# Attention and routed experts on one core: projections moved between the quads, sums over keys for two quads at a time

**Profile.** The page is one execution under the profiler, slowest core; times in us unless marked ns, Lnnn a source line. Parts: engine busy times, 40 slices in busy tenths (PEclk is TensorE's granted clock), DMA queues, the critical chain, the costliest instruction groups (busy, mean ns, idle before and its releaser), DMA issues.

```text
span 670.7 us, 12312 instructions
## 1 busy us (share of the span) xinstructions
PE 578.8 (86%) x4158; PEld 285.3 (43%) x4158; DVE 480.8 (72%) x1094; ACT 377.7 (56%) x852; POOL 163.5 (24%) x250
## 2 busy tenths in 40 slices
PE   5697799999899999999999998999999505999940
PEld 3344344434344343343333342333332305999940
DVE  6768689888989788989988888889600262555525
ACT  2205547666567656676767665677799322444413
POOL 6613701010350100430000000700000033555545
PEclk9859899999999999999999998999999856999985
DMA  6502322110120101020100000000000012222233
GB/s 174 169 22 73 98 82 66 38 51 16 37 83 21 33 6 47 6 80 2 51 2 20 0 2 1 30 6 0 1 2 1 1 47 55 66 64 67 61 109 103
DMA packets 35209, 30.08 MB, mean 45 GB/s; under 512 B 4370, under 2 KB 32988, under 8 KB 35148
## 3 DMA queue, kind: packets, MB, share of 16 engines
q1 hardware_dynamic: 30336, 22.86, 11.8%
q0 software_dynamic: 2272, 4.72, 2.1%
q10 hardware_dynamic: 2540, 1.72, 0.8%
HBM read 12.80 MB, written 6.85 MB: 29 GB/s over the span
## 4 chain that ended last, share of the span: by engine, by line
PE 53%; DVE 15%; issue 15%; POOL 8%; DMA 4%; SPq 2%; ACT 1%; POOLq 0%; ACTq 0%; DVEq 0%
PE bank L1201 15%; PE scoresT L1186 13%; PE bank L1125 11%; DVE mpart L882 9%; POOL expert_rows L652 6%; PE scoresT L1125 5%; PE scoresT L1089 2%; PE scoresT L1188 1%; PE bank L1127 1%; DMA xres<-in_L_attn_x 1%; POOL probs L645 1%; PE bank L1103 1%; POOL routed_rows L602 1%; DVE stats L896 1%; PE bank L1153 1%
## 5 line engine op out<-in xcount | busy, mean ns | idle before, releaser
L740 ACT ACTIVATE probs<-scoresT 128x512 f32<-128x512 f32 (+3 forms) x640 | 297.8, 541 | 130.6 <-PE scoresT L1186 67.8
L882 DVE TENSOR_REDUCE mpart<-bank 128x1 f32<-128x512 f32 (+3 forms) x432 | 248.7, 604 | 33.7 <-PE bank L1127 16.5
L1186 PE MATMUL scoresT<-QA,KA 110*128 110x512 bf16 (+3 forms) x640 | 215.1, 351 | 1.9 <-DMA QA<-mT 1.2
L1125 PE MATMUL bank<-KA,QA 107*128 107x512 bf16 (+3 forms) x432 | 153.7, 360 | 12.0 <-DVE mpart L882 6.7
L1201 PE MATMUL bank<-probs,vaug 128*9 128x512 f32 (+3 forms) x1280 | 147.7, 534 | 0.1
L882 DVE TENSOR_REDUCE mpart<-scoresT 128x1 f32<-128x512 f32 (+1 forms) x208 | 125.7, 604 | 16.2 <-PE scoresT L1127 9.3
L1186 PEld LDWEIGHTS scoresT<-QA,KA 110*128 110x128 bf16 x640 | 62.0, 98 | 96.0 <-ACT probs L740 58.4
L1125 PE MATMUL scoresT<-KA,QA 107*128 107x512 bf16 (+1 forms) x208 | 73.7, 354 | 5.1 <-DVE mpart L882 4.8
L1125 PEld LDWEIGHTS bank<-KA,QA 107*128 107x128 bf16 x432 | 42.7, 99 | 76.6 <-DVE mpart L882 53.2
L580 POOL CAST msplit<-negm 128x16 bf16<-128x16 f32 x16 | 3.1, 196 | 272.7 <-DVE negm L889 272.7
L1263 PE MATMUL scoresT<-probs,late_use 128*128 128x128 f32 (+1 forms) x468 | 63.7, 278 | 0.4 <-ACT probs L789 0.4
(11 more groups left out here) (149 smaller groups left out, 489.3 us busy)
## 6 DMA issues: line engine op xcount, KB each, us to landing
KA<-late_use SPq DMA_DIRECT2D x27, 128.0 KB
QA<-pro SPq DMA_DIRECT2D x108, 32.0 KB
pro<-in_L_ffn_w SPq DMA_DIRECT2D x16, 176.0 KB, 2.4
probs<-routed_rows SPq DMA_DIRECT2D x39, 66.0 KB
pro<-const_cos_sin SPq DMA_DIRECT2D x8, 256.0 KB
pro<-expert_rows SPq DMA_DIRECT2D x4, 512.0 KB, 5.5
QA<-pro SPq DMA_DIRECT2D x18, 64.0 KB
xres<-in_L_attn_x SPq DMA_DIRECT2D x4, 256.0 KB, 7.2
```

The costliest lines, as they stand in the source:

```text
L740: nc.scalar.activation(probs[:, t % 2, hh, q0:QT], st[:, st_bank(m), q0:QT], ACT.Exp, scale=SCALE).then_inc(exp_done, 1)
L882: V.tensor_reduce(mpart[:, n % 4, c, bb * G + hh:bb * G + hh + 1], max_bank(k)[:, 0:w], X, ALU.max).then_inc(max_read, 1)
L1125: last = M.matmul(dst[:, 0:w], QA[0:SPAN, h, bb * P:(bb + 1) * P], KA[0:SPAN, h, c * QT:c * QT + w], start=True, stop=True)
L1186: last = M.matmul(dst[:, q0:QT], KA[0:ROWS, h, bass.ts(kb, P)], QA[0:ROWS, h, q0:QT], start=True, stop=True)
```

**Starting point.**

| what | us |
| --- | --- |
| median of 3 runs (lowest, highest) | 672.12 (670.38, 674.59) |
| the profiled execution's own time | 672.58 |
| its span in the profile | 670.7 |
| busy in the span: TensorE, VectorE, ScalarE, GpSimd | 578.8, 480.8, 377.7, 163.5 |
| busy from 0 to 40: TensorE, VectorE, ScalarE | 25.9, 27.6, 10.0 |
| busy from 40 to 60 | 17.0, 16.3, 5.5 |
| busy from 60 to 80 | 15.3, 15.1, 10.4 |
| busy from 80 to 100 | 18.7, 16.6, 8.5 |
| busy from 300 to 400 | 98.6, 86.9, 68.3 |

**Reference program.**

```
q = rope(heads(x @ W_q.T + b_q));  k = rope(heads(x @ W_k.T + b_k));  v = heads(x @ W_v.T + b_v)
scores = einsum('bhtd,bhsd->bhts', q, k)
probs  = softmax((scores + causal mask) / sqrt(8))
x = layernorm(x + einsum('bhts,bhsd->bhtd', probs, v) @ W_o.T + b_o)
s = softmax(x @ gate_w.T);  sel = the 2 largest of s + expert_bias
out = layernorm(x + sum over sel of (silu(s_e x @ w1[e]) * (s_e x @ w3[e])) @ w2[e])
```

**Change tried.** The values of tiles 1, 2 and 3 become items at quads 3, 4 and 11, the four products of tile 3 items at quads 6 to 9, each with its rotation (`rotate_last`); the last tile is split, rounded and loaded at quads 10 to 12 instead of 4 to 8. Ahead of the first quad TensorE does all of quad 0's maxima rather than three. Sums over keys are done at even t for quads t - 2 and t - 1, and `probs` has three buffers in place of two. To make room for the third, `z2` has one buffer, `attnT` lies in `late_use`, and `padrow` is halved and numbered twice. Expert weights are loaded one step later.

```diff
-KEYS_AT = {3: 2, 8: 3}
+KEYS_AT = {3: 2, 12: 3}
+VALUES_AT = {3: 1, 4: 2, 11: 3}
+PRODUCTS_AT = {6: 0, 7: 1, 8: 2, 9: 3}
-LAST_TILE_AT = 4
-RESIDUAL_AT = range(8, 8 + TILES)
+LAST_TILE_AT = 10
+RESIDUAL_AT = range(12, 12 + TILES)
...
-        probs = sb("probs", [P, 2, G, QT])
+        probs = sb("probs", [P, BUFFERS, G, QT])      # BUFFERS = 3
...
@@ scalar
-                    if t >= 2:
-                        act.wait_ge(pv_done, t - 1)
+                    if t >= BUFFERS:
+                        act.wait_ge(pv_done, t - BUFFERS + 1)
@@ vector
+            def rotate_last(no, j):
+                if j == 0:
+                    dve.wait_ge(table_loaded[TILES - 1], 32)
+                if j % 2 == 0:
+                    dve.wait_ge(rope_done, 2 * (TILES - 1) + j // 2)
+                dve.wait_ge(side_ready, no + 1)
+                V.scalar_tensor_tensor(out=rot[:, j % 2, :], in0=side[:], scalar=b_qk[:, j:j + 1],
+                                       in1=cos_sin[:, j % 2, bass.ts(TILES - 1, QT)], op0=ALU.add, op1=ALU.mult).then_inc(side_read, 1)
+                if j % 2:
+                    ...
+                    V.tensor_tensor(ropes[:, (TILES - 1) % 2, j // 2, :], rot[:, 0, :], rot[:, 1, :], ALU.add).then_inc(rope_done, 1)
...
+                if kind == "product":
+                    rotate_last(no, i)
+                if kind == "value":
+                    dve.wait_ge(side_ready, no + 1)
+                    add_v_bias(i).then_inc(side_read, 1)
...
-            for i in range(TILES):
-                add_v_bias(i)
+            add_v_bias(0).then_inc(v_read, 1)
             for k in range(AHEAD):
                 reduce_max(k)
             last_max(0)
             V.memset(acc[:], 0.0).then_inc(dve_const, 1)
-            rotate(TILES - 1)
@@ tensor
+                if kind == "product":
+                    last = M.matmul(side[:], w_qk[:, i, :], xT[:, bass.ts(TILES - 1, QT)], start=True, stop=True)
+                if kind == "value":
+                    last = project_v(i)
...
-            for i in range(TILES):
-                project_v(i)
+            project_v(0).then_inc(v_ready, 1)
             pe.wait_ge(dve_const, 5)
             for k in range(AHEAD):
                 max_task(k)
-            project_qk(TILES - 1)
-            pe.wait_ge(v_read, TILES)
+            pe.wait_ge(v_read, 1)
             job("shift", 0)
-            pe.wait_ge(qk_read, 4 * TILES)
-            pe.wait_ge(dve_const, 6)
+            pe.wait_ge(qk_read, 4 * (TILES - 1))
             for t in range(QUADS + TAIL):
                 ahead = list(range(tasks_done(t - 1), tasks_done(t))) if t < QUADS else []
                 if t == 0:
-                    for k in ahead[0:3]:
+                    for k in ahead:
                         max_task(k)
-                    ahead = ahead[3:]
+                    ahead = []
...
-                if 1 <= t <= QUADS:
+                if t % 2 == 0 and 2 <= t <= QUADS:
+                    weigh(t - 2)
                     weigh(t - 1)
```

More of the change, by code:

```diff
@@ L106 @@
 LEAD = 6
+BUFFERS = 3
 def first_query(t):
@@ L151 @@
 EVEN, ODD = 0, 1
-KEYS_AT = {3: 2, 8: 3}
+KEYS_AT = {3: 2, 12: 3}
+VALUES_AT = {3: 1, 4: 2, 11: 3}
+PRODUCTS_AT = {6: 0, 7: 1, 8: 2, 9: 3}
 CONSTANTS_AT = 2
-LAST_TILE_AT = 4
-RESIDUAL_AT = range(8, 8 + TILES)
+PADS_AT = 17
+LAST_TILE_AT = 10
+RESIDUAL_AT = range(12, 12 + TILES)
 def is_last(i):
@@ L202, in side_jobs @@
             put(t + d, kind, i)
+    for t, i in VALUES_AT.items():
+        put(t, "value", i)
+    for t, j in PRODUCTS_AT.items():
+        put(t, "product", j)
     assert max(jobs) < QUADS + TAIL
@@ L258, in build @@
         vaug = sb("vaug", [P, BLOCKS, H, C + 1])
-        probs = sb("probs", [P, 2, G, QT])
+        probs = sb("probs", [P, BUFFERS, G, QT])
         osb = sb("osb", [P, 2, QT])
         attn = sb("attn", [P, BPT, D])
-        attnT = sb("attnT", [P, BPT, P])
         late_use = sb("late_use", [P, PARTS * QT])
         x1T = late_use[:, 0:BPT * P].rearrange("p (b q) -> p b q", b=BPT)
-        z2 = late_use[:, BPT * P:3 * BPT * P].rearrange("p (s b d) -> p s b d", s=2, b=BPT)
+        z2 = late_use[:, BPT * P:2 * BPT * P].rearrange("p (b d) -> p b d", b=BPT)
+        attnT = late_use[:, 2 * BPT * P:3 * BPT * P].rearrange("p (b q) -> p b q", b=BPT)
         recip = sb("recip", [P, BPT, G])
@@ L294, in build @@
         routed = sb("routed", [P, BPT * TOPK, W])
-        padrow = sb("padrow", [P, 2 * E, W])
+        padrow = sb("padrow", [P, E, W])
         pad_first = sb("pad_first", [P, E], I32)
@@ L354, in build @@
         dve_const = sem("dve_const")
+        pads_numbered = sem("pads_numbered")
         spares_written, pads_written = sem("spares_written"), sem("pads_written")
@@ L471, in _ @@
                 n = STEP_AT[t]
-                if t == FIRST_QUAD[n] and GROUPS <= n < GROUPS + E:
-                    sp.wait_ge(v_ready, TILES)
+                if t == FIRST_QUAD[n] and GROUPS < n <= GROUPS + E:
+                    sp.wait_ge(side_read, JOB_NO["value", TILES - 1] + 1)
                     sp.wait_ge(rests, 4 * TILES)
-                    load_expert(n - GROUPS)
+                    load_expert(n - GROUPS - 1)
                 if t == FIRST_QUAD[n + 1] - 1 and n + GROUPS < STEPS:
@@ L485, in _ @@
             sp.wait_ge(pad_first_ready, 1)
+            sp.wait_ge(pads_numbered, 1)
             for e in range(E):
@@ L541, in constants @@
                 link(nc.gpsimd.memset(padrow[:], 0.0))
-                link(nc.gpsimd.iota(padrow[:, :, D:D + 1].bitcast(I32), pattern=[[P, 2 * E], [0, 1]], base=T * TOPK, channel_multiplier=1))
+                link(nc.gpsimd.iota(padrow[:, :, D:D + 1].bitcast(I32), pattern=[[P, E], [0, 1]], base=T * TOPK + E * P, channel_multiplier=1))
                 nc.gpsimd.iota(iota_e[:], pattern=[[1, E]], base=0, channel_multiplier=0, allow_small_or_imprecise_dtypes=True)
@@ L620, in _ @@
                     subtract_second(2)
+                if t == PADS_AT:
+                    pool.wait_ge(spares_written, 16)
+                    nc.gpsimd.iota(padrow[:, :, D:D + 1].bitcast(I32), pattern=[[P, E], [0, 1]], base=T * TOPK, channel_multiplier=1).then_inc(pads_numbered, 1)
                 if t == CONSTANTS_AT:
@@ L739, in _ @@
                         act.wait_ge(st_ready, m + 1)
-                        nc.scalar.activation(probs[:, t % 2, hh, q0:QT], st[:, st_bank(m), q0:QT], ACT.Exp, scale=SCALE).then_inc(exp_done, 1)
+                        nc.scalar.activation(probs[:, t % BUFFERS, hh, q0:QT], st[:, st_bank(m), q0:QT], ACT.Exp, scale=SCALE).then_inc(exp_done, 1)
                 if t in FIRST_QUAD[1:]:
@@ L752, in _ @@
                     act.wait_ge(pool_const, 2)
-                    act.dma_start(xs_dram[E * CAP:XS_ROWS, :].rearrange("(e p) w -> p e w", p=P), padrow[:, E:2 * E, :]).then_inc(spares_written, 16)
+                    act.dma_start(xs_dram[E * CAP:XS_ROWS, :].rearrange("(e p) w -> p e w", p=P), padrow[:]).then_inc(spares_written, 16)
                 if t == LAST_TILE_AT:
@@ L763, in _ @@
                         act.wait_ge(side_ready, JOB_NO[kind, i] + 1)
-                        nc.scalar.activation(attnT[:], side[:].rearrange("p (b q) -> p b q", b=BPT), ACT.Copy).then_inc(side_read, 1)
+                        if i == 0:
+                            for k in (TILES - 2, TILES - 1):
+                                act.wait_ge(k_loaded[k], 16 * LOADS)
+                        nc.scalar.activation(attnT, side[:].rearrange("p (b q) -> p b q", b=BPT), ACT.Copy).then_inc(side_read, 1)
                     if kind == "normT":
@@ L868, in rotate @@
                     V.tensor_tensor(ropes[:, i % 2, j, :], rot[:, 0, :], rot[:, 1, :], ALU.add).then_inc(rope_done, 1)
-            def add_v_bias(i):
[L872 to L876, removed]
+            def rotate_last(no, j):
[7 more added lines that the diff above has]
+                if j % 2:
+                    dve.wait_ge(side_read, no + 1)
+                    dve.wait_ge(rests, 4 * (TILES - 1) - 6)
+                    V.tensor_tensor(ropes[:, (TILES - 1) % 2, j // 2, :], rot[:, 0, :], rot[:, 1, :], ALU.add).then_inc(rope_done, 1)
+            def add_v_bias(i):
+                return V.tensor_tensor(vaug[:, i * BPT:(i + 1) * BPT, :, 0:C], side[:].rearrange("p (b h c) -> p b h c", b=BPT, h=H),
+                                       bcast(b_v[:].rearrange("p (h c) -> p h c", h=H), 1, BPT), ALU.add)
             def reduce_max(k):
@@ L920, in job @@
                     xi = xres[:, i * BPT:(i + 1) * BPT, :]
-                    V.tensor_tensor(z2[:, i % 2], side[:].rearrange("p (b d) -> p b d", b=BPT), xi, ALU.add).then_inc(side_read, 1)
+                    V.tensor_tensor(z2, side[:].rearrange("p (b d) -> p b d", b=BPT), xi, ALU.add).then_inc(side_read, 1)
                 if kind == "stats":
                     dve.wait_ge(side_read, JOB_NO["proj", i] + 1)
-                    moments(i, z2[:, i % 2])
```

(20 more changed lines are left out.)

**Estimate beforehand.** Up to 53 us one chain through TensorE and VectorE was taken to bound the kernel, from about 100 to 500 us a full TensorE with VectorE near it. 672 - 6 (prologue) - 8 (pairs) = 658 us, 8 in 10 between 647 and 669.

**Effect.** Change in run time: +4.2%.

| | before | after |
| --- | --- | --- |
| median, us (6 runs each) | 671.16 | 700.51 |
| lowest to highest | 670.14 to 674.59 | 697.44 to 704.34 |
| span of the profiled execution | 670.7 | 699.4 |

The change makes the kernel slower: ratio 1.0425, 95% interval 1.0393 to 1.0458, or 29.3 us.

What follows compares the result with a forecast made beforehand.

Steps and rivals of the forecast that it cites:

- The saving on TensorE: Sums over keys: two quads in one go save one entry and one fill, about 0.2 us a pair, 16 us over 80 pairs.
- I count half, 8 us: Sums over keys: VectorE's reductions want the whole quad and take part of the 16 us, so 8 us are counted.
- The third probs buffer keeps ScalarE from waiting: Sums for two quads: the third probs buffer keeps ScalarE from waiting on the longer burst; no size of its own.
- The way it could end slower: Bursts of 1.85 us drain VectorE's and ScalarE's banks: 32 us lost against 22 saved, 682 us; slower by over 1%: 0.09.
- The prologue: Before the first scores: values and products of tile 3 leave the chain, 11 us gained, 5 given back, net 6 us.
- The term given back: Quads up to 100 us: moved work, about 6.5 us on each of TensorE and VectorE, gives back 5 us.

**Why the prediction was wrong.**

The prediction was 658 us (647 to 669), faster; measured were 700.51 us, slower by 4.25% (3.93 to 4.58).

**The main cause.** The sums over keys of two quads in one go hold TensorE for 1.84 us, twice as long as one quad's. TensorE works in order, so for that time nobody gets a new maximum or score. VectorE has at most three banks of maxima in hand, and in the stage with maxima (from quad 16 to the last reduction) the median of its work in hand was only 1.25 us when such a burst began. In one burst read in full it had 0.88 us left and then stood for 1.36 us. VectorE is busy 87% of this stage (322.7 of 371 us in the kernel before) and can't make this up. Its idle time there rose from 48.3 to 70.2 us and the stage from 371.0 to 389.8 us; inside the bursts alone it rose from 6.7 to 29.7 us.

Four sets of runs bear on it. With one quad's sums at a time restored and all else of the change kept, the kernel took 671.16 us, ratio 0.9997 to the kernel before. With the pairs alone on the kernel before it took 703.95 us. With every reduction cut to half its columns, so that VectorE has time to spare, the pairs took 653.69 us and single sums 655.28 us, and in the stage with maxima the pairs were 7.9 us ahead. So the condition is VectorE's load, not the burst alone. With the pair's sums parted by two scores and two maxima the kernel took 683.50 us: about 17 of the 29 us hang on the unbroken length of the burst.

The Trainium skill, in "TensorE: Matmul & The Clock Gate", section "Step-by-step: what each phase is for", says that only weight loads are pulled ahead and "The MATMULs themselves stay in program order". The trace agrees: VectorE was out of work by 307.31 us (306.43 plus 0.88), and the next matmul of a maximum began at 308.29, right behind the sums.

**The saving on TensorE** (about 0.2 us a pair, 16 us in all): right in size. The time for which the sums hold TensorE fell by 8.1 us (136.1 to 128.1), and 79 entries fewer at 0.09 us make 7 us more by estimate, together 15 us. But in the stage with maxima TensorE's idle time rose by 12.9 us (12.8 to 25.8), so there the saving became waiting. With VectorE relieved 7.9 us of it reached the time of the stage.

**"I count half, 8 us"** (the part of that saving that was to reach the time): this step failed. The pairs cost 29 us in the changed kernel and 33 us alone. The step took VectorE, the co-limiting engine, as something that takes a part of a gain, and put VectorE's wait during the longer burst at nothing. Saved TensorE time is worth something only where TensorE ends the wait; an engine at 87% that is fed by TensorE answers to when its work comes. The count should have been of idle time per burst: the work that VectorE had in hand in the kernel before, 1.27 us in the median, covers the 0.98 us of one quad's sums and not the 1.84 us of two.

**"The third probs buffer keeps ScalarE from waiting"**: wrong. The buffer frees ScalarE's output side, but its input, the scores, comes from the TensorE that is held. In the last step, which has no maxima, ScalarE is the limit, and the timeline of the kernel after shows it waiting 0.74 us in most pairs:

```profile
527.90 4.03 ACT L753 ACTIVATE probs<-scoresT 128x512 f32<-128x512 f32 x8 [0.74 <-PE scoresT L1221]
532.67 4.03 ACT L753 ACTIVATE probs<-scoresT 128x512 f32<-128x512 f32 x8 [0.74 <-PE scoresT L1221]
```

Seven waits of 0.74 to 1.23 us make 5.7 us there; in the kernel before it waited three times, 1.0 us in all. The step grew by 5.5 us (29.0 to 34.5), and by 5.3 us with relieved VectorE as well (29.2 to 34.5).

**The way it could end slower** (the burst drains the banks of VectorE and ScalarE, 0.4 us more idle time per pair, less 22 us of savings, 682 us): this was the mechanism, held at a chance of 0.09. The idle time was sized well: VectorE's additional 21.9 us over 62 pairs of the stage are 0.35 us a pair. What failed is the subtraction. Where VectorE's idle time sets the pace, the time saved on TensorE and in the prologue does not come off: 672 us and 80 times 0.35 make 700 us, without any savings.

**The prologue** (11 us gained, 5 us given back, 6 us net): the first score came 6.2 us earlier in the changed kernel and 8.7 us earlier with one quad's sums at a time, which has the same prologue. The 6.2 us are short because in that execution the chain came 3.4 us later to the first bias addition, ahead of all moved work; from there on it was 9.5 us shorter. The values gave 8.6 us, as forecast with 8.5; the products of tile 3, forecast with 3 us, gave about 1 us, as the rest of quad 0's 11 maxima took their place ahead of the first score. These sizes go with the granted clock of the stretch, 0.54 on average in the kernel after and 0.60 before; another kernel with the unchanged prologue took 2.7 us less for it at 0.75. With one quad's sums at a time nothing of the gain was left from quad 13 on. The moved items took it back between quads 6 and 12, at their own places, and not through VectorE's load: with VectorE relieved 8.3 us shrank to 1.0 us in the same quads. The term given back, 5 us in the forecast, was 7 to 9. Part of it is seen in the trace as GpSimd's split of the last tile, behind which ScalarE held back its exponentials. That is read from one chain of waits; no run took it away.

**What stays open.** About 12 of the 29 us stayed when the two quads' sums were parted but kept in the even quad. Of them 6.9 us stand in the stage with maxima and 3.4 us in the last step. In that stage the even quads took 4.0 us and the odd ones 2.1 us, and VectorE's idle time grew in the even ones by more (14.2 us) than it fell in the odd ones (6.6 us). That three banks are too few to level this is a reading; no run had more. The 1.4 us by which the work behind the last step got longer go with the granted clock: over the eight profiled kernels it took 145.7 to 146.1 us in three at a mean of 0.82, 147.1 to 147.5 us in four at 0.79 to 0.80, and 148.6 us in one at 0.78.

**What to carry to other kernels.**

Work that is joined in an in-order engine to save its entries is paid for by every engine that this one feeds: compare the length of the joined burst with the work that the consumers have in hand when it starts, read from a timeline over many bursts, and not with the number of banks. Where a consumer is near its limit, the idle time that each burst adds counts in full, and the time saved on the feeding engine may not be taken off it; where the consumer has time to spare, the joined work can still win. A head start in a prologue is worth only what is left of it behind the place where the moved work is done, so follow it quad by quad before it is put into the sum.

**What the runs showed of the hardware.**

Reading half the columns did not halve a reduction: its mean fell from 604 to 381 ns over the 432 of the two banks. By these two numbers some 158 ns of one don't depend on the columns (2 times 381 less 604), an estimate from the means of one mix of shapes. The shapes taken apart in the kernel after agree: 283, 418, 556 and 684 ns for 128, 256, 384 and 512 columns, that is 134 ns per 128 columns and about 150 ns besides.
